# Tanh in place of the sigmoid in a macaron block, and a new order of every engine's queue

## The edit

The decays, strengths and gates are computed as tanh of half the argument. For decays and strengths VectorE then does 0.5 t + 0.5 (`logistic`), and their consumers wait for that. For the gate POOL adds 1 in place to each 128x512 tile (`one`), and the output's scale is halved. One SiLU on a small tile stands at the head of ScalarE's queue in each feed-forward phase (`warm`). The order of the four engines' queues in an attention step is new, and so are the steps in which weights are loaded and split. Waits that guard the reuse of PSUM banks are also changed; these lines are left out below.

```diff
-JOB_STEPS = {0: (0, 1, 2), 1: (3, 4, 5), 2: (6, 7, 8), 3: (9, 10, 11), 4: (12, 13, 14), 5: (15,), 8: (16, 17, 18, 19)}
-FIRST_JOB_STEP = -26
+JOB_STEPS = {0: (0, 1, 2), 1: (3, 4, 5), 2: (6, 7, 8), 3: (9, 10, 11), 4: (12, 13, 14), 5: (15,)}
+OUT_STEPS = {8: (16, 17, 18, 19)}
+FIRST_JOB_STEP = -25
...
+            def logistic(e):
+
+                if not 0 <= e < B:
+                    return
+                rows = ab[:, e % 2, :, 1:CX]
+                dve.wait_ge(a_ab, e + 1)
+                nc.vector.tensor_scalar(rows, rows, 0.5, 0.5, ALU.mult, ALU.add).then_inc(d_ab, 1)
...
-                dve.wait_ge(a_ab, e + 1)
+                dve.wait_ge(d_ab, e + 1)
...
                 hidden(b, 2)
+                logistic(b - 2)
                 cumulative(b - 2)
...
+                chain(nc.vector.tensor_scalar(bab[:, :], bab[:, :], 0.5, None, ALU.mult))
...
-                                     ACT.Sigmoid, bias=bab[:, :], scale=1.0 / WS).then_inc(a_ab, 1)
+                                     ACT.Tanh, bias=bab[:, :], scale=0.5 / WS).then_inc(a_ab, 1)
...
+            act.wait_ge(s_const, 4)
+            nc.scalar.activation(warm[:, :], nhalf[:, :], ACT.Silu)
...
+            def one(t, j):
+
+                if not known(t) or t % NC < NC - 1:
+                    return
+                n = t // NC
+                pool.wait_ge(m[f"act_gate{j}"], n + 1)
+                nc.gpsimd.tensor_scalar(gb[:, n % 2, j], gb[:, n % 2, j], 1.0, None, ALU.add).then_inc(m["pool_one"], 1)
...
-                    for j in range(U):
-                        pool.wait_ge(m[f"act_gate{j}"], n + 1)
+                    pool.wait_ge(m["pool_one"], U * (n + 1))
...
-                for job in jobs_of(s):
+                for job in jobs_of(s - 2) + jobs_of(s - 1, OUT_STEPS):
                     low_job(nc, kit, pool, job)
 
             def step(s):
+                system_low(s)
+                one(s + 2, 1)
+                state(s - 1)
+                weights(s)
+                one(s + 1, 2)
+                strengths(s + 2)
+                scaled_q(s - 1)
+                gated(s - 2)
+                one(s + 2, 0)
+                system16(s + 1)
+                first_inverse(s + 1)
                 root(s - 1)
                 low(s - 2)
-                system_low(s + 1)
-                strengths(s + 2)
-                state(s)
-                weights(s)
-                gated(s - 1)
-                system16(s + 2)
-                first_inverse(s + 2)
-                scaled_q(s + 1)
-                scaled_k(s + 1)
+                one(s + 2, 3)
+                scaled_k(s)
...
-                nc.vector.scalar_tensor_tensor(out=x, in0=bank[SUM][:, 0:H], scalar=1.0 / WS, in1=x,
+                nc.vector.scalar_tensor_tensor(out=x, in0=bank[SUM][:, 0:H], scalar=0.5 / WS, in1=x,
...
             def step(s):
+                tap(s + 2, 3, 1)
+                corrected(s - 1)
+                system(s + 1)
+                tap(s + 2, 3, 2)
                 level(s, 3)
-                tap(s + 2, 3, 2)
+                tap(s + 2, 3, 3)
                 tap(s + 3, 0, 1)
-                tap(s + 2, 3, 3)
                 statistics(s - 1)
                 tap(s + 3, 0, 2)
+                aggregated(s - 1)
                 level(s, 4)
-                aggregated(s - 1)
                 tap(s + 3, 0, 3)
+                mixing(s + 1)
+                tap(s + 3, 1, 1)
                 level(s + 1, 0)
-                tap(s + 3, 1, 1)
-                mixing(s + 1)
                 new_state(s - 1)
                 tap(s + 3, 1, 2)
+                level(s, 5)
+                tap(s + 3, 1, 3)
+                output(s - 2)
                 level(s + 1, 1)
-                tap(s + 3, 1, 3)
                 tap(s + 3, 2, 1)
-                level(s, 5)
+                decays(s + 2)
                 tap(s + 3, 2, 2)
-                output(s - 2)
-                decays(s + 2)
+                level(s + 1, 2)
                 tap(s + 3, 2, 3)
-                level(s + 1, 2)
                 residual(s)
-                system(s + 2)
-                corrected(s)
-                tap(s + 3, 3, 1)
...
-                nc.scalar.activation(gb[:, n % 2, j], bank[PJ[j % 2]][:, :], ACT.Sigmoid, scale=1.0 / WS)\
+                nc.scalar.activation(gb[:, n % 2, j], bank[PJ[j % 2]][:, :], ACT.Tanh, scale=0.5 / WS)\
...
             def step(s):
+                affine(s - 2)
+                acc(s + 2, 3)
+                gate(s + 2, 2)
+                level(s, 2)
+                silu(s + 2, 0)
+                gate(s + 2, 3)
                 silu(s + 2, 1)
-                gate(s + 2, 2)
-                gate(s + 2, 3)
-                silu(s + 2, 0)
-                acc(s + 2, 3)
-                silu(s + 2, 2)
-                level(s, 2)
+                gate(s + 3, 0)
                 acc(s + 3, 0)
                 weights(s)
-                gate(s + 3, 0)
+                silu(s + 2, 2)
                 level(s, 3)
                 silu(s + 2, 3)
+                acc(s + 3, 1)
+                high(s - 2)
                 first_inverse(s + 1)
-                high(s - 2)
-                acc(s + 3, 1)
                 gate(s + 3, 1)
                 level(s, 4)
+                normed(s - 1)
                 level(s + 1, 0)
-                normed(s - 1)
                 acc(s + 3, 2)
                 kdecayed(s + 1)
+                level(s, 5)
                 right_side(s)
                 level(s + 1, 1)
-                level(s, 5)
-                affine(s - 1)
                 first_solution(s)
...
             def step(s):
+                level_b(s, 2)
+                gram_k(s + 1)
                 correction(s - 1)
                 project(s + 3, 0, 0)
                 project(s + 3, 0, 1)
                 project(s + 3, 0, 2)
                 level_a(s, 3)
                 read(s - 1, 0, U // 2)
+                read(s - 1, U // 2, U)
                 level_b(s, 3)
-                read(s - 1, U // 2, U)
-                update(s - 1)
-                first_inverse(s + 1)
                 project(s + 3, 1, 0)
-                level_a(s, 4)
                 project(s + 3, 1, 1)
                 project(s + 3, 1, 2)
+                level_a(s, 4)
+                first_inverse(s + 1)
+                gram_q(s + 1)
+                update(s - 1)
                 level_b(s, 4)
                 level_a(s + 1, 0)
-                gram_q(s + 1)
-                level_b(s + 1, 0)
                 project(s + 3, 2, 0)
                 project(s + 3, 2, 1)
+                k_turned(s + 1)
                 project(s + 3, 2, 2)
+                level_b(s + 1, 0)
                 level_a(s, 5)
+                output(s - 2)
+                level_b(s, 5)
                 level_a(s + 1, 1)
-                k_turned(s + 1)
                 v_turned(s)
                 state_k(s)
+                project(s + 3, 3, 0)
                 level_b(s + 1, 1)
-                output(s - 2)
-                level_b(s, 5)
                 out_turned(s - 1)
-                project(s + 3, 3, 0)
                 first_solution(s)
                 project(s + 3, 3, 1)
+                level_a(s + 1, 2)
                 project(s + 3, 3, 2)
-                level_a(s + 1, 2)
                 check_solution(s)
-                gram_k(s + 2)
-                level_b(s + 1, 2)
...
+def jobs_of(s, steps=JOB_STEPS):
 
     group, at_step = divmod(s + FIRST_JOB_STEP, NC * B)
-    return [JOBS * (group + 1) + x for x in JOB_STEPS.get(at_step, ()) if 0 <= group < HG - 1]
+    return [JOBS * (group + 1) + x for x in steps.get(at_step, ()) if 0 <= group < HG - 1]
```

More of the change, by code:

```diff
@@ L88, in ffn_phase @@
         down16 = wq16[:, 2 * KT * FF:].rearrange("p (m n) -> p m n", m=MT)
-        nhalf = sb("nhalf", [P, TT]); epsd = sb("epsd", [P, TT]); minus = sb("minus", [P, TT])
+        nhalf = sb("nhalf", [P, TT]); epsd = sb("epsd", [P, TT]); minus = sb("minus", [P, TT]); warm = sb("warm", [P, TT])
         bn = sb("bn", [P, norms, TT, 6]); mv = sb("mv", [P, norms, TT, 2])
@@ L125, in ffn_phase @@
         d_bn = of_norms("dve_stats"); d_mv = of_norms("dve_mean"); d_zl = of_norms("dve_zl")
-        d_h = sem("dve_hidden"); d_y = sem("dve_y"); d_g, d_b = for_first("dve_g", "dve_bcol")
+        d_h = sem("dve_hidden"); d_y = sem("dve_y"); d_g, d_b, d_ab = for_first("dve_g", "dve_bcol", "dve_ab")
         g_var = of_norms("pool_var"); g_rs = of_norms("pool_rstd"); g_sh = of_norms("pool_shift")
@@ L191, in _ @@
                         load_job(nc, kit, w, sp, job)
-                    sp.wait_ge(a_ab, b + 1)
+                    sp.wait_ge(d_ab, b + 1)
                     for h in range(HG):
@@ L674, in strengths_turned @@
                     return
-                pe.wait_ge(a_ab, e + 1)
+                pe.wait_ge(d_ab, e + 1)
                 for c in range(NC):
@@ L773, in attention_phase @@
```

(58 more changed lines are left out.)

## What the kernel has to compute

```python
x = L0_attn_x                                  # [8, 512, 256] float32
x = x + 0.5 * ffn(layernorm(x))                # gate, up, down matmuls, 256 -> 768 -> 256
x = x + attn(layernorm(x))
x = x + 0.5 * ffn(layernorm(x))

# attn: 16 heads of width D = 128
q = silu(causal_conv(x @ Wq))                  # 4 taps, per channel
k = silu(causal_conv(x @ Wk)) * D ** -0.5
v = silu(causal_conv(x @ Wv))
alpha = sigmoid(x @ Wa + ba)                   # the decay, one number per head and token
beta = sigmoid(x @ Wb + bb)                    # the strength
for each token:                                # state St, 128 x 128 per head
    err = St k - v
    St = alpha * St - beta * outer(err, k)
    o = St q
o = layernorm_of_each_head(o) * ln_w + ln_b
g = sigmoid(x @ Wg)                            # the gate
return (o * g) @ Wo
```

## The kernel as it stood

| quantity | value |
|---|---|
| median time of 3 runs | 2579.32 us (2579.14 to 2581.09) |
| profiled execution's own time | 2582.29 us |
| its span | 2580.1 us |
| mean granted TensorE clock | 0.978 of full |
| PE (matmul) busy | 2401.2 us, 93% |
| ACT (ScalarE) busy | 2018.4 us, 78% |
| DVE (VectorE) busy | 1993.1 us, 77% |
| POOL (GpSimd) busy | 1659.0 us, 64% |

### One profiled run, no edit

One profiled execution on the slowest core, in us unless ns is written; L12 is line 12 of the kernel. 1 busy time (PEld: TensorE's weight loads), 2 busy tenths in 40 slices (PEclk: granted clock), 3 DMA queues, 4 the chain that ended last, 5 costly groups with the idle time before them and its releaser, 6 DMA issues. The chain is left out here.

```text
span 2580.1 us, 64359 instructions
## 1 busy us (share of the span) xinstructions
PE 2401.2 (93%) x24496; PEld 1838.1 (71%) x24496; DVE 1993.1 (77%) x4217; ACT 2018.4 (78%) x3848; POOL 1659.0 (64%) x1929
## 2 busy tenths in 40 slices
PE   4996899999999999999999999999999999999598
PEld 2553677777777777777777777777777777777365
DVE  5555888888878788888788888888778888887254
ACT  2884788888888788888887888888888888887364
POOL 7662566666677666666676666667766666666365
PEclk8998999999999999999999999999999999999799
DMA  5000111111121011111111111111111111111001
GB/s 137 22 14 8 34 30 28 27 29 31 36 55 40 23 30 30 30 31 30 47 42 38 31 30 31 29 27 40 50 38 30 29 27 28 29 31 28 23 26 41
DMA packets 80610, 87.86 MB, mean 34 GB/s; under 512 B 21937, under 2 KB 50609, under 8 KB 80177
## 3 DMA queue, kind: packets, MB, share of 16 engines
q1 hardware_dynamic: 80304, 83.75, 12.5%
HBM read 77.83 MB, written 5.90 MB: 32 GB/s over the span
## 5 line engine op out<-in xcount | busy, mean ns | idle before, releaser
L1496 PE MATMUL a_bank<-k_z,k_kqv 128*128 128x512 f16 x2304 | 588.8, 380 | 11.9 <-DVE a_kb L1073 5.9
L1187 ACT ACTIVATE a_inv<-a_bank 128x512 f16<-128x512 f32 x640 | 383.8, 605 | 123.2 <-PE a_bank L1354 122.8
L1004 DVE TENSOR_TENSOR k_y<-a_bank,k_masks 128x256 f16<-128x256 f32 x768 | 320.0, 420 | 176.8 <-PE a_bank L1340 169.1
L937 POOL TENSOR_TENSOR a_oa<-a_oa,a_gb 128x512 f32<-128x512 f32 x128 | 163.2, 1275 | 303.4 <-ACT a_oa L1221 303.4
L859 POOL TENSOR_TENSOR a_am<-a_at,k_ident 128x512 f16<-128x512 f32 x128 | 162.9, 1273 | 241.1 <-DVE a_at L989 241.1
L1496 PEld LDWEIGHTS a_bank<-k_z,k_kqv 128*128 128x128 f16 x2304 | 200.9, 98 | 155.4 <-issue 17.8
L1340 PEld LDWEIGHTS a_bank<-a_inv,a_am 128*128 128x128 f16 x3072 | 164.8, 98 | 198.3 <-ACT a_inv L1187 80.9
L1073 DVE SCALAR_TENSOR_TENSOR a_kb<-a_bank,k_prm,a_kb 128x511 f32<-128x511 f32 (+2 forms) x384 | 281.0, 739 | 19.1 <-ACT a_kb L1131 15.2
L1073 DVE SCALAR_TENSOR_TENSOR a_vb<-a_bank,k_prm,a_vb 128x511 f32<-128x511 f32 (+2 forms) x384 | 280.9, 739 | 2.2 <-ACT a_vb L1131 0.6
L1073 DVE SCALAR_TENSOR_TENSOR a_qb<-a_bank,k_prm,a_qb 128x511 f32<-128x511 f32 (+2 forms) x384 | 280.6, 738 | 1.8 <-ACT a_qb L1131 1.5
L1354 PE MATMUL a_bank<-a_inv,k_y 128*128 128x64 f16 x3072 | 273.2, 193 | 0.4 <-DVE k_y L1004 0.4
(11 more groups left out here) (151 smaller groups left out, 6831.1 us busy)
## 6 DMA issues: line engine op xcount, KB each, us to landing
a_decay<-decay_rows SPq DMA_DIRECT2D x128, 258.0 KB, 3.3
a_cum<-cumulative_rows SPq DMA_DIRECT2D x96, 258.0 KB, 3.3
stream<-in_L_attn_x SPq DMA_DIRECT2D x8, 512.0 KB, 6.8
out<-stream SPq DMA_DIRECT2D x8, 512.0 KB, 2.9
k_raw<-in_L_attn_Wk SPq DMA_DIRECT2D x16, 128.0 KB, 3.6
k_raw<-in_L_attn_Wq SPq DMA_DIRECT2D x16, 128.0 KB, 3.4
k_raw<-in_L_attn_Wv SPq DMA_DIRECT2D x16, 128.0 KB, 2.9
k_raw<-in_L_attn_Wg SPq DMA_DIRECT2D x16, 128.0 KB, 3.5
```

The lines of the kernel that those rows point to most:

```text
L937: nc.gpsimd.tensor_tensor(oa[:, :, :], oa[:, :, :], gb[:, n % 2, :, c * C:(c + 1) * C], ALU.mult).then_inc(m["pool_og"], 1)
L1004: nc.vector.tensor_tensor(even(y16[:, j], mb), bank[LEV[par]][:, 0:U * C // 2].rearrange("p (u b m) -> p u b m", u=U, m=mb), masks[:, j].r ...
L1187: nc.scalar.activation(both, bank[LEV[par]][:, :].rearrange("p (two b m) -> p two b m", two=2, m=mb), ACT.Copy).then_inc(m[f"act_lev{par}" ...
L1496: mm = pe.matmul(bank[PJ[j % 2]][:, :], wt, z16[:, zh, k, cols], start=(x == 0), stop=(x == 5))
```

## On the chip

New time over old: 0.9751, so faster.

The changed kernel takes 2515.9 us (median; 2515.5 to 2518.7), the kernel before 2580.2 us (2579.1 to 2581.9). The ratio is 0.9751, with a 95% interval of 0.9737 to 0.9766: 64.3 us less.

A forecast was written before the change was run, and what follows sets the result against it. TensorE was taken to bound attention, busy 486.3 of 500 us. Winning 40 of 57 us there and about 6 us in the first feed-forward block gave 2579 - 46 = 2533 us, 2500 to 2570 in 8 of 10 cases.

The forecast's parts named there:

- 40 us in attention: Attention phase: of the 57 us in which TensorE waits there, 40 us were expected to be won.
- 6 us in the first feed-forward block: First feed-forward block: its table loads go too, winning about 6 us.
- ScalarE's loads reach TensorE through the evictions of the inverse's levels: Attention: without 164 us of table loads ScalarE stops falling behind, so TensorE's 39.2 us eviction waits per 500 us shrink.
- The cap: Attention: only TensorE's 13.7 us of waiting per 500 us, 2.7%, can be won, some 57 us over about 2,070 us.
- most of the 11.4 us of waits for the output weights would go: Attention, next group of heads: splitting output weights in another step removes most of TensorE's three waits, 11.4 us.
- POOL can hold the additions: Attention: 128 additions at 1275 ns add 163 us to POOL, reaching about 375 of 500 us, which it can hold.
- The rival: Attention: new order places work too close before its matmul, 0.6 us in 128 steps, 77 us, 2610 us; slower: chance 0.13.

## Looking back

### Why the prediction was right

The forecast was 2533 us, a gain of 46 us (40 us in attention, 6 us in the first feed-forward block), in a range from 2500 to 2570 us; measured were 2515.9 us, a gain of 64.3 us. Direction and mechanism hold, and sizes were off. That the time lay well inside the range is in part luck, for the misses offset each other: undisturbed pairs won 74 us, the changes of the group of heads lost 12.7 us, and the block won nothing. With the 74 and the 6 us and no loss at the changes it would have been 2500 us.

**The main cause** is that ScalarE's 128 table loads in attention, 1283 ns each, are gone. With tanh alone put into the kernel before, every queue in its old order and the adding of one left out, the time fell from 2578.5 to 2505.8 us (ratio 0.9718, interval 0.9704 to 0.9733). With the additions in and placed where POOL waited, still in the old order, it was 2509.0 us. The new order alone, with the sigmoid kept, gave 2555.4 us (0.9911). The two gains do not add: without loads the old and the new order take 2505.8 and 2506.5 us.

**That ScalarE's loads reach TensorE through the evictions of the inverse's levels** was right. An undisturbed pair of the kernel before has four loads, 5.1 us, and is 2.2 us shorter with tanh alone, in just the two steps that the loads delay; TensorE's wait for those evictions fell from 39.2 to 9.1 us in that run. The rest was ScalarE's slack, as forecast.

**The cap, that only PE's idle time of 13.7 us in each 500 us can be won, about 57 us in all**, is the step that failed. Undisturbed pairs went from 65.79 to 63.48 us, 3.5%, or 74 us over the 32 pairs: more than the cap allows. (The 2,070 us of attention in that sum are too few as well: by the marks attention took 2185.6 us, which would make the cap 60 us.) PE's idle time is not all of its waiting. The page gives a matmul of 64 columns 193 ns, while in the traces such matmuls start some 29 ns apart, so a wait that follows one counts partly as busy. In 500 us early in attention (300 to 800 us) PE's idle time fell by 9 us, while the matmuls done rose by 3.8%, worth 19 us, and the time lost by the spacing of the matmuls fell by 17 us. The Trainium skill, "Perfetto Trace Analysis", § Identifying the Most-Contended Engine, calls matmul busy share a bad measure of distance to the roofline, since pipelined matmuls look smaller in a trace, and names the FLOPs done against the peak and the busy share of the weight loads instead. The traces agree in part: over that stretch matmul busy time rose by 1.9% and weight-load busy time by 3.1%, nearer the 3.8% of the work.

**That most of the 11.4 us of waits for the output weights would go** had the wrong sign in its effect. Those waits are gone, but with the weights split ahead of the scaled queries in POOL's queue, TensorE waits up to 8.3 us for the queries at each of the three changes of the group of heads, and then runs at about half clock (0.52 for 6.4 us at the first of them). The nine pairs about these changes cost 12.7 us more than before in the traces. With the queries moved ahead in POOL's queue the kernel took 2511.0 us, 5 us less, and the nine pairs 7 us less: part of the wait went on to the next inverse, and what holds the rest stays open.

**That POOL can hold the additions**, at about 375 of 500 us, was right for its share of time (391.9 us in the same 500 us), and not enough to price them. They took 1670 ns each, against the bound of 1275 ns taken from a multiply of that size. In the changed kernel they cost 9 us. In the old order they cost 3 us by the medians, which is not clear of the noise, where they filled waits of POOL, and 97 us where four of them stood within 14 us of its queue.

**The 6 us in the first feed-forward block** did not come. Its table loads went, 15 of them, and attention's first matmul still starts at 235.5 us instead of 235.9: they were off its path.

**The rival, a new order that costs TensorE 0.6 us in each step**, did not come about in undisturbed steps: without loads and additions the new order is 0.40 us faster in each undisturbed pair of four steps than the old. What it costs, 13.2 us, lies at the three changes of group.

### What to carry to other kernels

When an engine alternates between two activation functions that need different tables, write one with the function that shares the other's table before reordering anything: here that was worth 73 us, while the new order won 23 us with the loads there and nothing without them. An operation added to another engine is priced by its place in that engine's queue: the same 128 additions cost some 3 us or 97 us. And measure steps from mark to mark in the busiest engine's own timeline: PE's idle time showed about half of what its waiting was.

### What the runs showed of the hardware

**A table load cost its own 1283 ns and about 0.1 us of lost overlap.** In the kernel before, ScalarE's instruction ahead of a load ended at 1507.98 us, the load ran from 1507.99 to 1509.27, and the next SiLU started at 1509.29. Where no load stands between, that trace's instructions start about 0.1 us before the one ahead has ended; at a load they do not. The Trainium skill, "ScalarE: Activation LUTs", § What ACT_TABLE_LOAD costs, gives the same 1283 ns, but adds about 1380 ns of drain; this trace shows no such gap, and the measurement decides.

**A POOL addition that starts during a VectorE scan waits for the scan.** In the changed kernel the 103 additions that no scan overlapped took 1.48 to 1.51 us, and the 25 that started during a scan 2.40 to 2.47 us. With the additions spread over the old order, 29 started 0.25 to 0.62 us into a scan and took 1.89 to 2.41 us. In both kernels each of them ended 1.28 to 1.30 us after its scan. The scans did not pay for it: 28 of those 29 kept their 1.22 us. Scans of the changed kernel beside an addition took 2.02 us on average, but 24 of these 25 also ran beside POOL's scaling of the state (`a_zs`), which had started just under 0.1 us ahead of the scan, and the 25th took 1.23 us. The Trainium skill, "GPSIMD Engine Reference", § 8. Key points, says that POOL shares its SBUF interfaces with VectorE and contends with instructions of two SBUF inputs, as the scan is; the traces agree for the additions that start inside a scan.

**An addition with one tensor input took longer than a multiply with two**: 1.49 us alone against 1.27 us, for 128x512 float32 in both.

**TensorE's clock fell within a wait of 8.3 us.** At the first change of the group of heads in the changed kernel, the granted clock was 1.00 before the wait, 0.76 on average in it and 0.52, about its level of 1.2 GHz, in the 6.4 us after it, and 1.00 again then. The kernel before had a low clock at that change too, 0.77 and 0.80 in two stretches of 4 us.
